# A graph-attention block: order of the parts' sum, the mask term and the split in VectorE's slots

## The edit

In VectorE's program, the sum of head h-1 now comes directly behind the AND of head h+1 and ahead of the keeping of the mask term. In slot 7, the last of a graph, where the second split and the first AND of the next graph stand, the sum of head 6 now comes ahead of both. No instruction is added or removed, and the other engines' programs stay as they are.

```diff
                     if h < H - 1:
                         mask_g(b, p, h + 1)
                     elif front:
+                        sum_parts(b, p, h - 1)
                         split(b + 1, 1 - p, 1)
                         mask_g(b + 1, 1 - p, 0)
+                    if h and not (front and h == H - 1):
+                        sum_parts(b, p, h - 1)
+                    elif not h and post:
+                        sum_parts(b - 1, 1 - p, H - 1)
                     if h == 3 and not front:
                         shifts(b - 1, 1, p_roots, p_shift)
                     if h - 1 in mterm_heads(b):
                         q = mterm_heads(b).index(h - 1)
                         find_lone(b, q)
                         keep_mterm(b, p, q)
-                    if h:
-                        sum_parts(b, p, h - 1)
-                    elif post:
-                        sum_parts(b - 1, 1 - p, H - 1)
```

## What the kernel has to compute

```python
h = jnp.maximum(_layernorm(x, axis=-1), 0.0)
Wh = (h @ W).reshape(Bx, Nx, H, HEAD_DIM)
s1 = jnp.einsum('bnhd,d->bnh', Wh, a1)
s2 = jnp.einsum('bnhd,d->bnh', Wh, a2)
e = s1[:, :, None, :] + s2[:, None, :, :] + edge_emb[edge_types]
e = jnp.where(e > 0, e, 0.2 * e)
e = jnp.where((adj == 0)[..., None], jnp.float32(-1000000000.0), e)
alpha = jax.nn.softmax(e, axis=2)
h = jnp.einsum('bijh,bjhd->bihd', alpha, Wh).reshape(Bx, Nx, OUT_F)
...
x = x + jax.nn.elu(hn)    # hn: layer norm of h, with gamma and beta
```

## Where the time went without the edit

| | |
|---|---|
| median of 3 runs | 519.85 us (519.33 to 521.18) |
| the profiled execution | 523.36 us, its span 521.6 us |
| VectorE (DVE) busy | 469.0 us, 90% |
| ScalarE (ACT) busy | 456.3 us, 87% |
| TensorE (PE) busy | 416.6 us, 80% |
| GpSimd (POOL) busy | 400.6 us, 77% |
| AND, L727, 64 times | 2318 ns each |
| sum of the parts, L731, 64 times | 999 ns each |
| keeping of the mask term, L746, 64 times | 352 ns each |

### Profiler output for the unedited kernel

The page is one execution under the profiler, slowest core; times in us unless marked ns, Lnnn a source line. Parts: engine busy times, 40 slices in busy tenths (PEclk is TensorE's granted clock), DMA queues, the critical chain, the costliest instruction groups (busy, mean ns, idle before and its releaser), DMA issues.

```text
span 521.6 us, 15609 instructions
## 1 busy us (share of the span) xinstructions
PE 416.6 (80%) x6544; PEld 392.1 (75%) x6544; DVE 469.0 (90%) x736; ACT 456.3 (87%) x548; POOL 400.6 (77%) x200
## 2 busy tenths in 40 slices
PE   0867999789789698697978988697987998579930
PEld 0546999589788698596976878687986898569930
DVE  4177799999999999998999999999999999996796
ACT  3499999999999989999899989999999999996202
POOL 3129799999967798579977699979999699999401
PEclk9988899979979989798989899899998999797985
DMA  5654929377205923178033943169022422100021
GB/s 111 97 222 128 215 102 151 95 198 131 89 34 171 164 78 123 44 219 150 1 123 93 210 107 123 40 201 167 4 83 84 165 82 83 52 31 1 3 82 40
DMA packets 14387, 56.00 MB, mean 107 GB/s; under 512 B 1584, under 2 KB 1968, under 8 KB 10224
## 3 DMA queue, kind: packets, MB, share of 16 engines
q1 hardware_dynamic: 12144, 46.62, 24.4%
q0 software_dynamic: 2176, 8.39, 16.1%
HBM read 75.71 MB, written 4.46 MB: 154 GB/s over the span
## 4 chain that ended last, share of the span: by engine, by line
POOL 24%; issue 24%; DVE 21%; ACT 17%; PE 12%; POOLq 0%; DVEq 0%; ACTq 0%
POOL g L384 21%; ACT g L601 12%; DVE g L727 6%; PE acc L503 5%; PE mps L524 3%; DVE sumg L731 3%; DVE xp L839 3%; DVE xp L836 3%; POOL rs L372 2%; ACT xn L637 2%; PE fps L471 1%; DVE summ L746 1%; DVE xp L828 1%; ACT mask L621 1%; DVE agg L898 1%
## 5 line engine op out<-in xcount | busy, mean ns | idle before, releaser
L384 POOL TENSOR_SCALAR g<-s1bc,bigs 128x1024 uint8<-128x1024 f32 x161 | 339.1, 2107 | 57.8 <-PE acc L503 23.1
L601 ACT ACTIVATE g<-s1bc,bigs 128x1024 fp8e4<-128x1024 f32 x335 | 352.5, 1136 | 0.1
L503 PE MATMUL acc<-xp,g 128*128 128x102 bf16 x4096 | 215.7, 216 | 33.4 <-DVE sumg L731 31.4
L503 PEld LDWEIGHTS acc<-xp,g 128*128 128x128 fp8e4 x4096 | 209.6, 100 | 37.2 <-issue 36.5
L727 DVE TENSOR_TENSOR g<-g,mask 128x2048 uint32<-128x2048 uint32 x64 | 148.3, 2318 | 7.2 <-ACT g L601 3.3
L524 PE MATMUL mps<-xp,mask 128*128 128x136 bf16 x1536 | 128.0, 248 | 26.2 <-DVE summ L746 26.2
L524 PEld LDWEIGHTS mps<-xp,mask 128*128 128x128 fp8e4 x1536 | 122.8, 105 | 27.7 <-issue 27.5
L372 POOL TENSOR_TENSOR rs<-var,minus_half 128x8 f32<-128x8 f32 x16 | 53.4, 3336 | 47.3 <-DVE var L888 40.1
L731 DVE TENSOR_REDUCE sumg<-acc 128x272 f32<-128x816 f32 x64 | 63.9, 999 | 0.0
L645 ACT ACTIVATE agg<-agg,shift,rs 128x128 f32<-128x128 f32 x60 | 24.0, 481 | 26.5 <-DVE shift L766 26.5
L839 DVE TENSOR_TENSOR xp<-xp 128x2176 f32<-128x2176 f32 x8 | 25.2, 3145 | 0.1
(11 more groups left out here) (77 smaller groups left out, 327.4 us busy)
## 6 DMA issues: line engine op xcount, KB each, us to landing
s1bc<-s_rows SPq DMA_DIRECT2D x32, 1024.0 KB, 6.1
adj<-in_adj_dram POOLq DMA_DIRECT2D x8, 1024.0 KB, 15.5
x_res<-in_x_dram SPq DMA_DIRECT2D x9, 512.0 KB, 3.9
x_ln<-in_x_dram SPq DMA_DIRECT2D x7, 512.0 KB, 5.6
out_dram<-x_res SPq DMA_DIRECT2D x7, 512.0 KB, 2.8
out_dram<-x_res SPq DMA_DIRECT2D x2, 256.0 KB, 2.0
s_rows<-sT SPq DMA_DIRECT2D x8, 32.0 KB
w_sb<-in_L_gnn_W_dram SPq DMA_DIRECT2D x1, 64.0 KB, 3.7
```

The costliest lines, as they stand in the source:

```text
L384: pool.tensor_scalar(gu8[:, h % NG, j, :], s1bc[:, h, :], BIG, bigs2[p][:, j, h:h + 1], ALU.mult, ALU.add).then_inc(gen_pool, 1)
L503: last = nc.tensor.matmul(acc[h % 2][:, t, 0:CP].rearrange("p (a c) -> p a c", a=PARTS), g8[:, h % NG, j, t * P:(t + 1) * P], xp16[p][:, j ...
L601: nc.scalar.activation(g8[:, h % NG, j, :], s1, ACT.Relu, bias=bigs2[p][:, j, h:h + 1], scale=BIG, saturate=False).then_inc(gen_act, 1)
```

## Measured

New time over old: 0.9898, so faster.

The changed kernel took 516.15 us in the median (515.31 to 517.19, 5 runs), the one before 519.85 us (519.33 to 521.18, 5 runs). The ratio of the runs is 0.9898 with a 95% interval of 0.9872 to 0.9924; the two medians alone give 0.993.

What follows compares the result with a forecast made beforehand. VectorE was taken to set the pace in the middle graphs, with only its waiting to win. The time before, 519.85 us, less 0.4 us in the first graph gave 519.5 us, range 517.4 to 521.9.

Steps and rivals of the forecast that it cites:

- the change removes no VectorE work: VectorE in the middle graphs: nearly gapless timeline, no work removed, so only its waiting can be won.
- an earlier sum for TensorE wins nothing by itself: TensorE starts a head some 1 us sooner (one sum, 0.999 us), which by itself gains nothing.
- the other slots: First graph's first mask term: the sum fits into VectorE's 1.36 us wait; TensorE gives back half, about 0.4 us remain.
- The way to slower: TensorE idles about 1 us longer before second mask terms; 0.5 to 1 us more in five graphs, about 523 us.

## Looking back

### Why the prediction was wrong

**The main cause.** The kernel went from 519.85 to 516.15 us because GpSimd no longer holds up VectorE's second split. The last slot's sum reads PSUM; in its 0.99 us GpSimd's pending tile of g gets its reads done, and the split behind it takes 2.41 us in place of 3.25. Over seven graphs this is 5.9 of the 6.9 us that VectorE's busy time lost. The change in the last slot alone gave 0.76% (interval 0.53% to 0.99%), where the ratio of the full change gives 1.02%. With the sum early for TensorE too, but behind the split, the split kept its 3.22 to 3.25 us in six of seven graphs and no gain could be measured (ratio 0.9987, 0.9964 to 1.001); in the seventh GpSimd stood idle, and the split took 2.41 us. With the lone test and the keep of the mask term (0.72 us) ahead of the split in place of the sum, and the sum left last, 0.6% were gained. And with GpSimd filling its tiles with zeros, without reading SBUF, the split took 2.42 us in the old order; GpSimd mostly stood idle then, but where such fills ran beside a split, it took 2.42 us as well.

**The step that failed: "the change removes no VectorE work", so it can win only waits.** From this the prediction got a gain of 0.4 us. No instruction was removed, but the duration of an instruction is not work alone. The prediction gave the split no term, as if its length could not change, and looked only at idle time; the split lost 5.9 us in all. A hold-up by the other engine stands in the trace as a longer instruction, not as idle time, and so the views of waits do not name it. It could be read before the change: the second split took 2.43 us at the start and 3.22 to 3.25 us in every later graph, on the same shape. The Trainium skill, "SBUF — State Buffer", section "Who interferes with whom", says that a VectorE instruction with two inputs in SBUF contends with a GpSimd instruction that reads SBUF, and that a reduction never does. The runs agree: 3.25 against 2.41 us for the split, a subtraction with both inputs in SBUF, and 0.99 to 1.00 us for the sum throughout both kernels.

**Right: an earlier sum for TensorE wins nothing by itself.** TensorE's wait for the sum fell from 31.4 to 6.1 us with the full change, and to 7.9 us in the run with the sum behind the split, which gained nothing that could be measured (up to 0.36% is not excluded). With the sum left last, and the keep of the mask term ahead of the split, TensorE waited 28.6 us for the sum, and the kernel was faster.

**Near in size, by luck: the other slots.** Forecast was 0.4 us, from VectorE's wait of 1.36 us for the first graph's first mask term, into which the sum should fit. With only these slots changed the kernel took 0.19% less (0.02% to 0.36%), about 1 us. The place named isn't shown, though: that wait is also absent (lone test at 56.30 us with no idle before it) from the run in which only the last slot was changed and the first graph kept its old order there. With the sum behind the split, the old order there as well, it was 0.94 us. It differs from one execution to the next.

**The way to slower isn't shown.** A longer idle of TensorE was to slow the second mask term, at about 523 us in all. The idle did grow, by 0.91 us. In one middle graph the term was slow behind it: idle of 3.27 us, a granted clock of 0.50 (1.2 GHz), 5.60 us in place of 3.71, and a wait of 1.59 us for VectorE. But in another one it took 3.71 us behind 3.28 us of idle, and in the last graph 4.99 us behind 5.62, where it had taken 5.60 behind 4.71. In total VectorE's waits for the mask term fell, from 11.3 to 8.9 us, and with the last slot alone changed they were 8.2 us.

**What limits the gain.** ScalarE is likely next: VectorE waits 5.3 us for its part of g, before 3.3. With GpSimd filling zeros, and so without any hold-up by its reads, a graph in the middle takes 57.25 us from AND to AND (60 or so before), and in that run VectorE waits 22.5 us for ScalarE.

### What to carry to other kernels

Where an engine is busy without a gap, compare durations of one instruction on one shape across the trace, the smallest against the usual one; an excess that steps (2.41 or 3.25 us) can be a hold-up by another engine, and a reorder can win it without removing any work. The other engine shows it too: its tile of 1.11 us took 4.22 us. Between VectorE operations with two inputs in SBUF, a piece of work that reads PSUM let GpSimd's pending read through here, and it should be as long as what is pending needs (0.99 us left nothing of the hold-up, 0.72 us left 0.12). Before judging a reorder by the waits it shortens, ask what the moved instruction leaves free while it runs.

### What was not expected of the hardware

A pending tile of GpSimd is not let in at each boundary of two VectorE operations. In six graphs of the kernel before it passed over the boundary from the first split to the ELU step, which finishes the graph before and kept its 1.21 us, and got in at the next one, ahead of the second split, each time ending 0.98 or 0.99 us after the split's start. Why that boundary and not the one before was not tried. Also, the hold-up reaches far beyond this instruction: taking GpSimd's reads away cut VectorE's busy time by 37.5 us, 8% of it. Among what became shorter is an operation with one input only, on 64 elements per partition (L817): 0.61 us in the mean before, 0.20 us without the reads.
